# Bias additions of a cross-attention and feed-forward kernel moved into the matrix products

### What does this kernel compute?

```python
def block_quant(v):            # blocks of 32 along the last axis share an exponent, 3 mantissa bits
    scale = exp2(floor(log2(max(abs(block)))) - 3)
    return round(v / scale) * scale

n = layernorm(x)               # no gain, no shift
q = (n @ wq.T) / sqrt(32);  k = ctx @ wk.T;  v = ctx @ wv.T        # 16 heads of 32, 77 keys
o = softmax(q @ k.T + attn_bias) @ v
x = x + o @ proj_w.T + proj_b                                      # first bias, 512
n = layernorm(x)
h = gelu(block_quant(n) @ block_quant(w_fc).T + b_fc)              # second bias, 2048
x = x + block_quant(h) @ block_quant(w_proj).T + b_proj            # third bias, 512
```

### What does the change do?

The three biases (3072 numbers, six rows of 512) are loaded once. GpSimd splits each number into three bf16 terms that add up to it; the terms go out to DRAM and come back as 18 rows of `b_rows`, whose other rows are zero. `pick` holds, for each of the six bias rows, a 128x128 matrix of zeros with ones in the three rows of that bias's terms. A matmul of `pick[:, i, :]` with `b_rows` thus puts bias i into all 128 rows of a PSUM bank, and it becomes the first matmul of each accumulation: one per hidden bank (four a tile), one per projection and one per second product. GELU reads the PSUM bank and writes SBUF; VectorE's additions of b_fc and GpSimd's of proj_b and b_proj are gone, and with them their semaphores. TensorE's next use of a hidden bank waits for GELU. `hexp` now lies in the place of `ham`, and the staging rows of the split lie in `o_rows`, so that the first attention output waits until the terms are stored.

```diff
-            def load_row(dst, src, n, loaded):
-                sp.dma_start(dst, src.rearrange("(a n) -> a n", a=1).to_broadcast([P, n])).then_inc(loaded, 16)
+            def load_b(src, first, n):
+                rows = slice(first * (D // P), (first + n) * (D // P))
+                sp.dma_start(b_raw[rows], src.rearrange("(r n) -> r n", n=P)).then_inc(b_loaded, 16)
+
+            def place_b():
+
+                sp.wait_ge(b_lo_ready, 1)
+                sp.dma_start(b_scratch.rearrange("t (r n) -> r t n", n=P), b_terms).then_inc(b_stored, 16)
+                sp.wait_ge(b_stored, 16)
+                sp.wait_ge(zeroed, 8)
+                sp.dma_start(b_rows[0:3 * BS, :], b_scratch.rearrange("t (s n) -> (t s) n", n=D)).then_inc(b_rows_ready, 16)
...
             place_values()
-            sp.wait_ge(vals_placed, 16 * len(runs))
-            load_row(bpj_all, b_proj, D, bpj_loaded)
+            place_b()
             for t in range(2, TILES):
                 load_bias(t)
                 load_chunk(t)
-            sp.wait_ge(biased, 2 * TILES)
-            load_row(bfc_all, b_fc, F, bfc_loaded)
...
-            def biased_x(t):
-                pool.wait_ge(xn_ready, t + 1)
-                nc.gpsimd.tensor_tensor(x_all[:, t, :], x_all[:, t, :], projb_all[:], ALU.add).then_inc(xb_ready, 1)
+            def place_pick():
+
+                nc.gpsimd.memset(pick[:], 0.0).then_inc(pick_steps, 1)
+                for term in range(3):
+                    pool.wait_ge(pick_steps, term + 1)
+                    nc.gpsimd.affine_select(out=pick[:], in_=pick[:], compare_op=ALU.not_equal, fill=1.0,
+                                            base=-BS * term, pattern=[[-1, BS], [0, P]],
+                                            channel_multiplier=1).then_inc(pick_steps, 1)
...
-            def biased_x2(t):
-                if t == 0:
-                    pool.wait_ge(bpj_loaded, 16)
-                pool.wait_ge(xn2_ready, t + 1)
-                nc.gpsimd.tensor_tensor(x_all[:, t, :], x_all[:, t, :], bpj_all, ALU.add).then_inc(x2b_ready, 1)
...
             def gelu(t, k):
                 part = hid_slot[t % 3][:, k * D:(k + 1) * D]
-                act.wait_ge(hid_ready, 4 * t + k + 1)
-                nc.scalar.activation(part, part, ACT.Gelu).then_inc(gelu_ready, 1)
+                act.wait_ge(u_done, 4 * t + k + 1)
+                at_least(act, hq_ready, 4 * (t - 2))
+                nc.scalar.activation(part, bank[k], ACT.Gelu).then_inc(gelu_ready, 1)
...
-            def hidden(t, k):
-                part = slice(k * D, (k + 1) * D)
-                if t == 0 and k == 0:
-                    dve.wait_ge(bfc_loaded, 16)
-                dve.wait_ge(u_done, 4 * t + k + 1)
-                at_least(dve, hq_ready, 4 * (t - 2))
-                nc.vector.tensor_tensor(hid_slot[t % 3][:, part], bank[k], bfc_all[:, part], ALU.add).then_inc(hid_ready, 1)
...
             def project_upper(t):
                 pe.wait_ge(o_hi_ready, t + 1)
                 at_least(pe, x2_ready, t)
+                nc.tensor.matmul(bank[PJ_BANK], pick[:, B_PROJ, :], b_rows[:], start=True, stop=False)
                 for g in range(G):
-                    nc.tensor.matmul(bank[PJ_BANK], o_hi[:, g, :], wp_hi[:, g, :], start=g == 0, stop=False)
+                    nc.tensor.matmul(bank[PJ_BANK], o_hi[:, g, :], wp_hi[:, g, :], start=False, stop=False)
                     nc.tensor.matmul(bank[PJ_BANK], o_hi[:, g, :], wp_lo[:, g, :], start=False, stop=False)
...
                     if T3_BANKS[t] == 0:
-                        pe.wait_ge(hid_ready, 4 * (t - 1) + 1)
+                        pe.wait_ge(gelu_ready, 4 * (t - 1) + 1)
...
             def hidden(t, k):
-                at_least(pe, hid_ready, 4 * (t - 1) + k + 1)
+                at_least(pe, gelu_ready, 4 * (t - 1) + k + 1)
+                nc.tensor.matmul(bank[k], pick[:, B_FC + k, :], b_rows[:], start=True, stop=False)
                 for c in range(DC):
                     last = nc.tensor.matmul(bank[k], xq_t[:, t % 2, c, :], wfc_t[:, c, k * D:(k + 1) * D],
-                                            start=c == 0, stop=c == DC - 1)
+                                            start=False, stop=c == DC - 1)
                 last.then_inc(u_done, 1)
...
             def second_product(t, hf):
                 if hf == 0:
                     at_least(pe, y_ready, t - 1)
+                    nc.tensor.matmul(bank[D_BANKS[t % 2]], pick[:, B_OUT, :], b_rows[:], start=True, stop=False)
                 pe.wait_ge(hq_t_ready, 2 * t + hf + 1)
```

More of the change, by code:

```diff
@@ L29, in at_least, with xattn_ffn @@
         eng.wait_ge(sem, value)
-def xattn_ffn(nc, x, ctx_t, bias, wq, wk, wv, wp, proj_b, w_fc, b_fc, w_proj, b_proj, out):
+def xattn_ffn(nc, x, ctx_t, bias, wq, wk, wv, wp, proj_b, w_fc, b_fc, w_proj, b_proj, out, b_scratch):
     S, D = x.shape
@@ L56, in xattn_ffn @@
     NB, XB = F // BLOCK, D // BLOCK
+    B_FC, B_PROJ, B_OUT, BS = 0, F // D, F // D + 1, F // D + 2
+    BR = BS * D // P
     WCH = F // D
@@ L90, in xattn_ffn @@
         x_all = sb("x_all", [P, TILES, D], F32)
-        projb_all = sb("projb_all", [P, D], F32)
+        pick = sb("pick", [P, BS, P], BF16)
+        b_rows = sb("b_rows", [P, D], BF16)
         ctx_sb = sb("ctx_sb", [P, DC, KEYS], F32)
@@ L128, in xattn_ffn @@
         ham = sb("ham", [P, NB], F32)
-        hexp = sb("hexp", [P, NB], I32)
+        hexp = ham[:].bitcast(I32)
         hmag = sb("hmag", [P, 2, NB], F32)
@@ L137, in xattn_ffn @@
         wq_raw, wp_raw = raw_pj[:, 0:DC, :], raw_pj[:, DC:, :]
-        bfc_all = bias_in[:].rearrange("p a b -> p (a b)")[:, 0:F]
-        bpj_all = v_rows[:].rearrange("p h v -> p (h v)")[:, 0:D]
+        b_stage = o_rows[0:BR, :].rearrange("p (k n) -> p k n", n=P)
+        b_raw, b_rest = b_stage[:, 0, :], b_stage[:, 1, :]
+        b_terms = b_stage[:, 2:4, :].rearrange("p k n -> p (k n)").bitcast(BF16)[:, 0:3 * P].rearrange("p (k n) -> p k n", n=P)
         q_lo = [q_lo_first[:], wq_lo[:].rearrange("p t (g n) -> p g t n", n=P)]
@@ L168, in xattn_ffn @@
         wk_loaded, wv_loaded, wp_loaded = sem("wk_loaded"), sem("wv_loaded"), sem("wp_loaded")
-        ctx_loaded, projb_loaded = sem("ctx_loaded"), sem("projb_loaded")
-        bfc_loaded, bpj_loaded = sem("bfc_loaded"), sem("bpj_loaded")
+        ctx_loaded, b_loaded = sem("ctx_loaded"), sem("b_loaded")
+        b_hi_ready, b_rest_ready, b_mid_ready = sem("b_hi_ready"), sem("b_rest_ready"), sem("b_mid_ready")
+        pick_steps = sem("pick_steps")
+        b_lo_ready, b_stored, b_rows_ready = sem("b_lo_ready"), sem("b_stored"), sem("b_rows_ready")
         bias_loaded = [sem(f"bias_loaded{i}") for i in range(2)]
@@ L183, in xattn_ffn @@
         o_hi_ready, o_lo_ready, pj_done = sem("o_hi_ready"), sem("o_lo_ready"), sem("pj_done")
-        xb_ready, x2_ready, x2b_ready = sem("xb_ready"), sem("x2_ready"), sem("x2b_ready")
+        x2_ready = sem("x2_ready")
         wchunk_loaded = [sem(f"wchunk_loaded{i}") for i in range(2)]
@@ L191, in xattn_ffn @@
         x_sum, xq_ready, t3_done, xq_t_ready = sem("x_sum"), sem("xq_ready"), sem("t3_done"), sem("xq_t_ready")
-        u_done, hid_ready, gelu_ready, h_sum_pool = sem("u_done"), sem("hid_ready"), sem("gelu_ready"), sem("h_sum_pool")
+        u_done, gelu_ready, h_sum_pool = sem("u_done"), sem("gelu_ready"), sem("h_sum_pool")
         h_amax, h_exp, h_mag, h_sum = sem("h_amax"), sem("h_exp"), sem("h_mag"), sem("h_sum")
@@ L262, in _ @@
             load_weight(ctx_sb[:], ctx_t, ctx_loaded)
+            load_b(b_fc, B_FC, F // D)
+            load_b(proj_b, B_PROJ, 1)
+            load_b(b_proj, B_OUT, 1)
             load_weight(wk_raw, wk, wk_loaded)
@@ L274, in _ @@
             load_weight(wp_raw, wp, wp_loaded)
-            load_row(projb_all[:], proj_b, D, projb_loaded)
             place_values()
-            sp.wait_ge(vals_placed, 16 * len(runs))
-            load_row(bpj_all, b_proj, D, bpj_loaded)
+            place_b()
             for t in range(2, TILES):
@@ L316, in quantize_weights, with split_b @@
                 nc.gpsimd.tensor_tensor(by_block(hq[:, c % 2, :], NB), w, magic, ALU.subtract).then_inc(wchunk_q, 1)
-            def biased_x(t):
-                pool.wait_ge(xn_ready, t + 1)
-                nc.gpsimd.tensor_tensor(x_all[:, t, :], x_all[:, t, :], projb_all[:], ALU.add).then_inc(xb_ready, 1)
+            def place_pick():
[5 more added lines that the diff above has]
+                                            channel_multiplier=1).then_inc(pick_steps, 1)
+            def split_b():
+                pool.wait_ge(b_loaded, 3 * 16)
+                nc.gpsimd.tensor_copy(b_terms[:, 0, :], b_raw).then_inc(b_hi_ready, 1)
+                pool.wait_ge(b_hi_ready, 1)
+                nc.gpsimd.tensor_tensor(b_rest, b_raw, b_terms[:, 0, :], ALU.subtract).then_inc(b_rest_ready, 1)
+                pool.wait_ge(b_rest_ready, 1)
```

(43 more changed lines are left out.)

### What did one profiled run look like?

One profiled execution on the slowest core, in us unless ns is written; L12 is line 12 of the kernel. 1 busy time (PEld: TensorE's weight loads), 2 busy tenths in 40 slices (PEclk: granted clock), 3 DMA queues, 4 the chain that ended last, 5 costly groups with the idle time before them and its releaser, 6 DMA issues.

```text
span 224.8 us, 4441 instructions; the slowest of 8 cores (219.8 to 224.8 us)
## 1 busy us (share of the span) xinstructions
PE 194.6 (87%) x1263; PEld 146.1 (65%) x1272; DVE 183.1 (81%) x280; ACT 127.8 (57%) x274; POOL 162.8 (72%) x142
## 2 busy tenths in 40 slices
PE   5479999988999999999999879999668787876774
PEld 5469757877889888898999569654324353442431
DVE  2597558898628678898989698999999999999951
ACT  0070524989566367879888874265454645446430
POOL 2473000997959789899999197968979898987760
PEclk9855699999999999999999996999999999999999
DMA  5999996347070436445104100000000101011012
GB/s 122 265 323 332 301 283 191 66 139 265 3 277 25 172 130 197 173 154 212 55 1 124 67 0 3 0 0 1 1 16 34 48 0 51 0 47 47 3 53 88
DMA packets 11055, 24.00 MB, mean 107 GB/s; under 512 B 2456, under 2 KB 3480, under 8 KB 10392
## 3 DMA queue, kind: packets, MB, share of 16 engines
q1 hardware_dynamic: 11032, 23.72, 32.8%
HBM read 21.46 MB, written 2.10 MB: 105 GB/s over the span
## 4 chain that ended last, share of the span: by engine, by line
PE 50%; DVE 22%; issue 10%; DMA 5%; ACT 5%; POOL 5%; DVEq 1%; SPq 1%; ACTq 0%; POOLq 0%
PE psum L916 7%; PE psum L966 5%; DVE ham L696 4%; PE psum L984 4%; DVE hid L691 3%; PE psum L1000 3%; PE psum L906 3%; DMA hid<-w_proj 3%; PE psum L871 3%; PE psum L874 3%; PE psum L931 3%; PE psum L878 3%; DMA x_all<-x 3%; PE psum L932 3%; PE psum L937 2%
## 5 line engine op out<-in xcount | busy, mean ns | idle before, releaser
L313 POOL TENSOR_TENSOR hid<-hid,hmag 128x2048 f32<-128x2048 f32 x8 | 29.2, 3647 | 23.7 <-DVE hmag L652 23.7
L422 ACT ACTIVATE prob<-prob,nmx 128x77 f32<-128x77 f32 x128 | 34.7, 358 | 2.1 <-DVE nmx L613 2.1
L984 PE MATMUL psum<-wpj_t,prob 128*128 128x512 bf16 x127 | 29.8, 379 | 5.5 <-ACT prob L471 5.4
L316 POOL TENSOR_TENSOR hq<-hid,hmag 128x2048 bf16<-128x2048 f32 x8 | 29.2, 3648 | 1.1
L389 POOL TENSOR_TENSOR hq<-hid,hmag 128x512 bf16<-128x512 f32 x24 | 27.5, 1170 | 3.4 <-DVE hid L713 3.4
L966 PE MATMUL psum<-wfc_t,xn 128*128 128x512 bf16 x120 | 28.7, 379 | 1.0 <-ACT xn L460 0.6
L916 PE MATMUL psum<-pairs 103*128 103x132 f32 x192 | 25.4, 280 | 2.5 <-ACT pairs L429 1.8
L916 PEld LDWEIGHTS psum<-pairs 103*128 103x128 f32 x192 | 23.1, 190 | 3.9 <-issue 3.6
L466 ACT ACTIVATE hid<-hid 128x512 f32<-128x512 f32 x24 | 15.0, 630 | 18.2 <-DVE hid L691 18.0
L984 PEld LDWEIGHTS psum<-wpj_t,prob 128*128 128x128 bf16 x128 | 11.7, 97 | 19.1 <-issue 7.3
L471 ACT COPY prob<-psum 128x1024 bf16<-128x1024 bf16 x16 | 16.1, 1010 | 12.3 <-PE psum L975 12.3
(11 more groups left out here) (103 smaller groups left out, 473.3 us busy)
## 6 DMA issues: line engine op xcount, KB each, us to landing
bias_in<-bias SPq DMA_DIRECT2D x8, 616.0 KB, 7.6
hid<-w_fc SPq DMA_DIRECT2D x4, 1024.0 KB, 11.4
hid<-w_proj SPq DMA_DIRECT2D x4, 1024.0 KB, 6.0
x_all<-x SPq DMA_DIRECT2D x8, 256.0 KB, 7.4
out<-x_all SPq DMA_DIRECT2D x8, 256.0 KB, 2.0
wfc_t<-wk SPq DMA_DIRECT2D x1, 1024.0 KB, 9.2
wpj_t<-wq SPq DMA_DIRECT2D x2, 512.0 KB, 11.1
wfc_t<-wv SPq DMA_DIRECT2D x1, 1024.0 KB, 12.7
```

Source lines behind the costliest of these rows:

```text
L313: nc.gpsimd.tensor_tensor(w, w, magic, ALU.add).then_inc(wchunk_sum, 1)
L316: nc.gpsimd.tensor_tensor(by_block(hq[:, c % 2, :], NB), w, magic, ALU.subtract).then_inc(wchunk_q, 1)
L422: last = nc.scalar.activation(part, part, ACT.Exp, bias=nmx[:, t % 2, h:h + 1])
L984: last = nc.tensor.matmul(bank[D_BANKS[t % 2]], hq_t[:, t % 2, c, :], wpj_t[:, c, :], start=c == 0, stop=c == FC - 1)
```

### How long did it take before?

| what | value |
|---|---|
| time, median of 3 runs | 226.75 us (226.55 to 227.3) |
| span of the profiled execution, slowest core | 224.8 us (eight cores: 219.8 to 224.8) |
| TensorE matmuls, busy | 194.6 us, 87% |
| VectorE, busy | 183.1 us, 81% |
| GpSimd, busy | 162.8 us, 72% |
| ScalarE, busy | 127.8 us, 57% |

### What did the forecast say?

VectorE was taken to bound the feed-forward, TensorE after the change. Gains of about 4.4 us (periods), 2 (filling) and 0.8 (last tile), less 1.6 in attention, made about 5.6 us less: 221.0 us, range 217.0 to 225.0.

### Did it help?

Run time went down by 3.8%.

The kernel takes 218.10 us (median of four runs) against 226.65 us before, so 8.55 us less. The ratio is 0.962, with an interval of 0.959 to 0.965. It is taken from the three runs at 217.89 to 218.14 us and leaves out a fourth of 245.63 us, in which four cores showed a granted clock of 0.80 to 0.83 where the others had 0.97 to 0.98. The profiled execution has a span of 215.3 us on its slowest core (211.2 to 215.3 over the cores), against 224.8 before.

What follows compares the result with a forecast made beforehand.

Steps and rivals of the forecast that it cites:

- this bound: Feed-forward: VectorE bounds it, busy all 10.00 us from 180 to 190 us; the change takes 2.7 us a tile from it.
- the forecast pace: Feed-forward: TensorE becomes the bound at 9.2 us, with 0.1 to 0.3 us of waits, 9.2 to 9.5 us a tile.
- The forecast loss in attention: Attention: seven projections each get one more matmul of 0.22 us on a full TensorE, costing 1.6 us.
- the gain per period: Feed-forward: five full periods give back 0.7 to 1.0 us each, about 4.4 us.
- The filling: Filling of the pipeline, where GELU also stood behind VectorE's additions: gives about 2 us.
- The last tile: Last tile: its maxima come an addition sooner, which gives about 0.8 us.
- The side remark on GpSimd: GpSimd loses one addition of 1.26 us, falling to about 8 us a tile; its saving in attention shortens nothing.
- The forecast's strongest rival: Feed-forward: TensorE waits for banks held until GELU, period stays 10.2 us, about 228.5 us; chance of slower 0.08.

### Why was the prediction right, and where its sizes were off?

**The main cause is VectorE's load in the feed-forward.** Before, VectorE was busy for all of a tile's 10.34 us and TensorE for 8.35 (tile 4 to tile 5 of core 7). Four of its additions, 0.68 us each, brought b_fc from PSUM to SBUF. With that bias alone put into the accumulation by a matmul and GELU reading PSUM, and the other two still added by GpSimd, the kernel took 219.57 us (226.24 before on that chip). With the change whole, but four additions of the same shape put back into VectorE's list where nothing waits for them, it took 231.41 us. So it is the load, and not the link between product and GELU, that counted. The prediction named this bound and forecast 5.6 us less; measured were 8.55. Part of VectorE's full list was not its own work, but small instructions held up beside GpSimd's additions, as told below; this the prediction did not have.

**The new bound is TensorE, at the forecast pace.** Forecast were 9.2 to 9.5 us a tile with some waiting; measured are 9.11 with none. VectorE fell to 7.8 to 8.2 us in the first three periods after tile 3, not to the 7.5 forecast. Without the three bias matmuls, the biases left out, the kernel took 211.15 us in place of 218.10, so the matmuls cost about 7 us, nearly as much as the whole change gains. In the steady part they cost only 0.3 to 0.8 us a tile, since GpSimd and VectorE then fill 8.3 to 8.8 us a tile. The forecast loss in attention, 1.6 us for seven matmuls on a full TensorE, came out as 1.05 on core 7. Two other cores with as early a clock lost 0.3 to 0.7, and those with a late clock lost nothing that shows, so its size is not settled. Two of the eight projections lie behind the point where it was read.

**The mis-sized term is the gain per period.** The prediction put "five full periods give back 0.7 to 1.0 us each, about 4.4 us", from one period in the steady middle (10.21 us). But the periods were not alike: on core 7 the one between tiles 3 and 4 took 12.36 us before, VectorE busy for all of it with 18 instructions in place of 16, and 9.12 after. This period alone gave 3.24 us, and the three after it 3.35 (1.1 each), together 6.6 for four periods. Either half of the change shortened the long one: with b_fc alone in the matmuls it took 9.11 us, with the other two alone 10.7. Of those 1.7 us, 1.1 were a single VectorE scaling of 128x16 numbers, which had taken 1.28 us beside GpSimd's addition and took 0.16 without it. The filling before it, from tile 0's first hidden product to tile 3's, gave 0.7 in place of 2, because the added matmuls lie there too: without them that stretch took 26.6 us, with them 29.7. The last tile gave 1.8 in place of 0.8. So the sum came as near as it did partly by luck: the filling, forecast 1.3 us too large, hides a third of what the other terms were short of. The 12.36 us stand in the trace of the kernel before; every period's length could have been read there.

**The side remark on GpSimd was too simple.** Its saving was taken as 1.26 us off its own list, which would fall to about 8 us, and no term of the sum came from it. Its list after the change is 8.8 to 9.1 us of 9.11: the sums it shares with VectorE take 1.53 us each where they took 1.27 to 1.31. And its additions did cost time: with proj_b and b_proj alone in the matmuls, b_fc still added by VectorE, the kernel took 223.11 us, 3.13 less, though VectorE had 16 instructions a tile as before. A VectorE scaling of 128x64 numbers that ran beside GpSimd's addition took 0.71 us and ended with it; without that addition it takes 0.18. That is the 0.53 us by which the period shrank, from 10.21 to 9.68. Left in beside the b_fc matmuls, GpSimd's two additions fill its list, up to 9.90 us of 9.90 a period, and cost about 1.5 us of the whole (219.57 against 218.10).

**The forecast's strongest rival, a slower kernel, did not come about.** It had TensorE waiting for PSUM banks that GELU holds, the period staying at 10.2 us and the time rising to 228.5. GELU takes 0.605 us out of PSUM, ScalarE stood idle for 1.3 us in all before 24 of its 32 GELU instructions, and TensorE has no gap in a period.

What stays open: why the last tile gave 1.8 us and not 0.8 was not tried by itself. From tile 7's first product to the end it takes 25.2 us before, 23.4 after, 24.1 to 24.7 with b_fc alone in the matmuls and 25.2 with the other two alone. So b_fc by itself gives 0.5 to 1.1 us of it, and the rest came only with both.

### What carries over to other kernels?

An addition that only brings a bias from PSUM to SBUF can become a matmul in the accumulation, if the engine that added is the one without gaps and TensorE has some: here 2.7 us of VectorE's work a tile went for 0.9 us of TensorE's (four matmuls of 0.22). Before summing over periods, read the length of every period, the first ones above all. And when an engine is relieved, look at what the others come to next: here three engines ended within 1 us of each other a tile (9.11, 8.83 and 8.17), so the next step must take work from all three.

### What did the runs show of the hardware that was not expected?

A VectorE instruction on few numbers lasted here until a GpSimd instruction beside it had ended: 128x64 numbers took 0.71 us beside an addition on GpSimd that ended 0.06 us before it, and 0.18 us without; 128x16 numbers took 1.28 us beside an addition of 1.26 us that started with it, and 0.16 us without. The Trainium skill's page "SBUF — State Buffer", section "Who interferes with whom", says that VectorE's `tensor_scalar` in a two-port mode and GpSimd share a pair of ports, and that whichever issues first keeps it for the whole instruction while the other blocks. The times agree, 0.71 us beside the addition that was there first and 0.18 us without; in which mode the instruction ran no row shows.

Cores of one run differ by 4 us, and the difference goes with TensorE's clock before 28 us. Busy time by stretch of the kernel before on two cores, the granted clock third from the end:

```profile
core 0: us, PE busy (x) PEld busy (x) DVE busy (x) ACT busy (x) POOL busy (x), PEclk, DMA share, GB/s
...
20.00:24.00 4.00, 4.00 (x15) 3.56 (x15) 1.17 (x4) 1.73 (x5) 1.62 (x4) 0.50 0.96 296
...
136.00:138.00 2.00, 2.00 (x18) 1.99 (x16) 1.83 (x4) 1.53 (x3) 1.73 (x4) 0.50 0.04 8
...
core 7: us, PE busy (x) PEld busy (x) DVE busy (x) ACT busy (x) POOL busy (x), PEclk, DMA share, GB/s
...
20.00:24.00 4.00, 4.00 (x19) 3.20 (x18) 2.44 (x6) 2.92 (x6) 1.56 (x3) 1.00 0.98 339
```

On core 0 TensorE still runs at the lower level, 1.2 GHz, from 20 to 24 us; on core 7 it is at 2.4 GHz, and its span is 219.8 us against 224.8. From 28 to 36 us both are at 2.4 GHz. The other cores fall in line: one more with the early clock has a span of 220.0 us, and the five with the late one 223.6 to 224.6. The kernel after has both kinds too (211.2 to 211.7 and 214.1 to 215.3 us), which is why one kind is compared above. Core 0 also fell to the lower clock at 136 to 138 us, after TensorE had waited 1.4 us. Core 4, whose TensorE had the same wait of 1.4 us, did not; it was 1.03 us ahead of core 0 at tile 0's second group of hidden products (126.24 against 127.27 us), before that fall, and 1.04 us ahead at 147.79 and 148.83 us, after it. So the fall cost nothing that shows.
